# Smaller first loads, three score groups shifted on GpSimd, style products moved into the prologue, and new instruction orders

### What does this kernel compute?

```python
# 0: rotate each group of four features by theta and phi
h = rotate(x, cos(theta), sin(theta), cos(phi), sin(phi))
# 1: adapter with an expert chosen per batch element, then a layer norm
a = gelu(h @ down_W.T + down_b)                       # 32 wide
a = where(valid, a @ expert_W[idx].T + expert_b[idx], a) + domain_emb[idx]
h = layernorm(a @ up_W.T + up_b + h) * ln_gamma + ln_beta
# 2: transformer block, modulated by an embedding of the time step
scale, shift = split(silu(sin_emb(timestep)) @ W_ada + b_ada)
n = layernorm(h) * (1 + scale) + shift
scores = q(n) @ k(n).T / sqrt(8) + bias[b, head]      # 16 heads of 8
p = softmax(where(mask, -inf, scores))
h = n + (p @ v(n)) @ Wo + bo
f = (layernorm(h) * g2 + beta2) @ W1 + b1             # 512 wide
h = h + (f * sigmoid(1.702 * f)) @ W2 + b2
# 3: per-token expert mixture, 8 experts of 512, the best two weighted
sty = relu(relu(subj_emb[id] @ hyp_w1 + ..) @ hyp_w2 @ sty_w1 + ..) @ sty_w2 + sty_b2
m = normalised(h) * (softplus(sty[:D]) + 1e-8) + sty[D:]
y = h + sum_e gate_e(m) * (relu(m @ exp_w1[e] + exp_b1[e]) @ exp_w2[e] + exp_b2[e])
```

### What does the change do?

- The tables "before" and "exp_b1" (96 columns) move out of the first load, `vec_sb`, into the last load of `mat_sb`. The first load on ScalarE's queue ends before the identity and the rotation pattern, which come in a load of their own (`s_ident`) behind the small tables.
- The zeros of the filler products are a constant read with stride 0, so that no memset of `idle` comes ahead of them; there are 24 fillers in place of 34. The products with two columns (`wide`) have 128 columns (`WIDE` 1 to 64).
- In steps 1, 2 and 3, GpSimd subtracts the row's extreme (`shifted`), and ScalarE then takes the exponential of all four heads in one activation (`exps_whole`). The other five steps are as they were.
- The style products and their evictions stand in the prologue, ahead of the queries; `biases` is cut in three parts, the last of which stands behind the first four weight splits.
- The order of calls changes on all engines.

```diff
-WIDE = 1
+WIDE = 64
...
-    ("hyp_b1", 1), ..., ("bv", 1), ("head4", HG),
-    ("before", E * E), ("exp_b1", E * FC))
+    ("hyp_b1", 1), ..., ("bv", 1), ("head4", HG))
...
-MAT, NMAT = table(
-    ("adapt_w", 128), ("rep_a", A), ("down_w", A), ("down_swap", A), ("ident", 128), ("turned", 128),
+MAT, NMAT = table(
+    ("rep_a", A), ("down_w", A), ("down_swap", A), ("adapt_w", 128), ("ident", 128), ("turned", 128),
...
+    ("before", E * E), ("exp_b1", E * FC))
...
-        idle = sb("idle", [128, 512], BF16)
+        zero = nc.const_aps.tensor(0.0, (128, 1), F32).bitcast(BF16)[:, 0:1]
...
+            def shifted(s):
+                b, g = divmod(s, GROUPS)
+                heads = slice(g * HG, (g + 1) * HG)
+                pool.wait_ge(s_max, s * 2 + 2)
+                pool.tensor_tensor(negs[:, b, heads, :], negs[:, b, heads, :], negmax[:, b, heads].unsqueeze(2).to_broadcast([128, HG, S]),
+                                   ALU.subtract).then_inc(s_shift, 1)
...
             constants()
+            masked()
             inverse_root(0, 0)
-            masked()
+            identity()
             inverse_root(1, 0)
-            identity()
-            biases()
             inverse_root(0, 1)
+            biases_loaded()
+            inverse_root(1, 1)
+            biases_split()
+            weights1_low(0)
+            shifted(1)
+            shifted(2)
+            shifted(3)
             weights2_low(0)
-            weights1_low(0)
-            inverse_root(1, 1)
             weights2_low(1)
             weights1_low(1)
+            biases_placed()
             weights1_low(2)
+            inverse_root(2, 0)
...
-                act.dma_start(mat_sb[:, 0:ADA_AT], mats[:, 0:ADA_AT]).then_inc(s_early, 16)
+                act.dma_start(mat_sb[:, 0:IDENT_AT], mats[:, 0:IDENT_AT]).then_inc(s_early, 16)
                 act.dma_start(sml_sb[:, 0:SML_LATE], smls[:, 0:SML_LATE]).then_inc(s_sml, 16)
+                act.dma_start(mat_sb[:, IDENT_AT:ADA_AT], mats[:, IDENT_AT:ADA_AT]).then_inc(s_ident, 16)
...
+            def exps_whole(s):
+                b, g = divmod(s, GROUPS)
+                heads = slice(g * HG, (g + 1) * HG)
+                act.wait_ge(s_shift, up_to(s, SHIFTED))
+                act.activation(probs[:, b, heads, :].rearrange("p h s -> p (h s)"), negs[:, b, heads, :].rearrange("p h s -> p (h s)"),
+                               ACT.Exp, scale=-1.0).then_inc(s_exp, 2)
...
             tables("silu_and_others")
+            subject_out()
             time_sines()
             time_silu()
+            style_first_out()
+            style_second_out()
             tables("natural_log_exp_and_others")
+            style_third_out()
             queries(0, 0)
-            subject_out()
             queries(0, 1)
             queries(0, 2)
+            style_values()
+            values(0)
+            style_exp()
+            style_log()
             queries(0, 3)
-            values(0)
-            style_first_out()
             exps(0)
-            style_second_out()
-            exps(1)
+            queries(1, 0)
+            queries(1, 1)
+            queries(1, 2)
+            exps_whole(1)
             turned_high(0)
-            style_third_out()
-            exps(2)
+            exps_whole(2)
             turned_high(1)
-            style_values()
-            exps(3)
+            exps_whole(3)
+            queries(1, 3)
             turned_high(2)
-            queries(1, 0)
             turned_high(3)
-            style_exp()
-            queries(1, 1)
-            style_log()
-            queries(1, 2)
             values(1)
-            tables("exp_and_others")
-            queries(1, 3)
-            context_turned(0)
             exps(4)
             exps(5)
+            context_turned(0)
+            tables("exp_and_others")
+            exps(6)
...
-                    pe.matmul(region, idle[:, 0:128], idle[:, 0:region.shape[-1]], start=True, stop=True)
+                    pe.matmul(region, zero.to_broadcast([128, 128]), zero.to_broadcast([128, region.shape[-1]]), start=True, stop=True)
...
-            pe.wait_ge(p_idle, 1)
-            filler(P[3][:, :], 11)
+            filler(P[3][:, :], 10)
...
-            filler(P[3][:, :], 11)
-            embedding_products()
             adapter_turn(1)
-            turn_normed(0)
-            masks(0)
             adapter_out(1)
             subject()
-            filler(P[3][:, :], 1)
+            filler(P[3][:, :], 4)
+            style_first()
+            embedding_products()
+            style_second()
+            masks(0)
+            turn_normed(0)
+            masks(1)
+            style_third()
+            masks(2)
             project_k(0)
             project_q(0)
-            masks(1)
-            masks(2)
             project_v(0)
+            style_products()
             scores(0)
-            style_first()
+            turn_normed(1)
             scores(1)
-            style_second()
             scores(2)
```

More of the change, by code:

```diff
@@ L62 @@
     ("b_scale", 1), ("b_shift", 1), ("bq", 1), ("bk", 1), ("g2", 1), ("beta2", 1), ("ln_g", 1), ("ln_b", 1),
-    ("hyp_b1", 1), ("hyp_b2", 1), ("sty_b1", 1), ("sty_g", 1), ("sty_b", 1), ("bv", 1), ("head4", HG),
-    ("before", E * E), ("exp_b1", E * FC))
-MAT, NMAT = table(
-    ("adapt_w", 128), ("rep_a", A), ("down_w", A), ("down_swap", A), ("ident", 128), ("turned", 128),
-    ("W_ada", 2 * D), ("gamma_rows", D), ("beta_rows", D), ("Wq", D), ("Wk", D), ("Wv", D),
-    ("Wo", D), ("sty_w1", SH // 2), ("hyp_w2", SH), ("W1", FF), ("W2", FF), ("router_w", E))
-ADA_AT, QKV_AT, STY_AT, LATE = MAT["W_ada"][0], MAT["Wq"][0], MAT["Wo"][0], MAT["W1"][0]
+    ("hyp_b1", 1), ("hyp_b2", 1), ("sty_b1", 1), ("sty_g", 1), ("sty_b", 1), ("bv", 1), ("head4", HG))
+MAT, NMAT = table(
+    ("rep_a", A), ("down_w", A), ("down_swap", A), ("adapt_w", 128), ("ident", 128), ("turned", 128),
+    ("W_ada", 2 * D), ("gamma_rows", D), ("beta_rows", D), ("Wq", D), ("Wk", D), ("Wv", D),
+    ("Wo", D), ("sty_w1", SH // 2), ("hyp_w2", SH), ("W1", FF), ("W2", FF), ("router_w", E),
+    ("before", E * E), ("exp_b1", E * FC))
+IDENT_AT, ADA_AT, QKV_AT, STY_AT, LATE = MAT["ident"][0], MAT["W_ada"][0], MAT["Wq"][0], MAT["Wo"][0], MAT["W1"][0]
 SML, NSML = table(
@@ L228, in ff_bank @@
             return P[2 if b == 0 and part == 1 else 7][:, part * 256:part * 256 + 256]
-        s_vec, s_x, s_early, s_sml, s_ada, s_qkv, s_sty, s_sml_late, s_mask, s_late, s_out = [
-            sem(n) for n in ("s_vec", "s_x", "s_early", "s_sml", "s_ada", "s_qkv", "s_sty", "s_sml_late", "s_mask", "s_late",
+        s_vec, s_x, s_early, s_ident, s_sml, s_ada, s_qkv, s_sty, s_sml_late, s_mask, s_late, s_out = [
+            sem(n) for n in ("s_vec", "s_x", "s_early", "s_ident", "s_sml", "s_ada", "s_qkv", "s_sty", "s_sml_late", "s_mask", "s_late",
                               "s_out")]
@@ L234, in build @@
         s_w = [sem(f"s_w{e}") for e in range(E)]
-        p_idle, p_ones, p_zero, p_zero_t, p_sty0, p_vones, p_half, p_eps, p_bf, p_mask, p_pick = [
-            sem(n) for n in ("p_idle", "p_ones", "p_zero", "p_zero_t", "p_sty0", "p_vones", "p_half", "p_eps", "p_bf", "p_mask", "p_pick")]
+        p_ones, p_zero, p_zero_t, p_sty0, p_vones, p_half, p_eps, p_bf, p_mask, p_pick = [
+            sem(n) for n in ("p_ones", "p_zero", "p_zero_t", "p_sty0", "p_vones", "p_half", "p_eps", "p_bf", "p_mask", "p_pick")]
         p_idf, p_a, p_t, p_idc, p_valid, p_oh4, p_hot_e, p_hots, p_invalid, p_hot_s, p_picked, p_passed = [
@@ L252, in build @@
         s_q, s_k, s_v, s_qT, s_kbd, s_vh, s_vl = [sem(n) for n in ("s_q", "s_k", "s_v", "s_qT", "s_kbd", "s_vh", "s_vl")]
-        s_score, s_max, s_exp, s_pt, s_hi, s_lo = [sem(n) for n in ("s_score", "s_max", "s_exp", "s_pt", "s_hi", "s_lo")]
+        s_score, s_max, s_shift, s_exp, s_pt, s_hi, s_lo = [sem(n) for n in ("s_score", "s_max", "s_shift", "s_exp", "s_pt", "s_hi", "s_lo")]
         s_cx, s_rsum, s_ctxv, s_tc, s_ctxT, s_z2 = [sem(n) for n in ("s_cx", "s_rsum", "s_ctxv", "s_tc", "s_ctxT", "s_z2")]
@@ L266, in build @@
         LOW_ON_DVE = (1, 3, 5, 7, 9, 11, 13, 15)
+        SHIFTED = (1, 2, 3)
         def up_to(n, mine):
@@ L313, in identity @@
             def identity():
-                pool.wait_ge(s_early, 16)
+                pool.wait_ge(s_ident, 16)
                 pool.tensor_copy(ident_bf[:, :], ident).then_inc(p_bf, 1)
@@ L319, in masked, with biases_loaded @@
                 pool.tensor_scalar(maskneg[:, :], mask_sb[:, :], MASKED, None, ALU.mult).then_inc(p_mask, 1)
-            def biases():
+            def biases_loaded():
                 pool.wait_ge(s_sml_late, 16)
@@ L326, in biases, with biases_split @@
                 pool.tensor_copy(bias_f[:, 128:], sml("rows_rep", PARTS)).then_inc(p_parts, 1)
+            def biases_split():
                 pool.wait_ge(p_parts, 2)
@@ L332, in biases, with biases_placed @@
```

(209 more changed lines are left out.)

6 lines of the change are left out of this document (2 added, 4 removed).

### What does the profiler show before the change?

One profiled execution on the slowest core, in us unless ns is written; L12 is line 12 of the kernel. 1 busy time (PEld: TensorE's weight loads), 2 busy tenths in 40 slices (PEclk: granted clock), 3 DMA queues, 4 the chain that ended last, 5 costly groups with the idle time before them and its releaser, 6 DMA issues.

```text
span 69.6 us, 2081 instructions; the slowest of 8 cores (68.4 to 69.6 us)
## 1 busy us (share of the span) xinstructions
PE 64.2 (92%) x700; PEld 49.9 (72%) x700; DVE 49.7 (71%) x223; ACT 46.1 (66%) x142; POOL 38.5 (55%) x60
## 2 busy tenths in 40 slices
PE   3998999899999899699999999999999999999960
PEld 1334963775568855547896599889799999899950
DVE  5249588893999698559789978466689949508840
ACT  0606238837999979999991227899359899369100
POOL 6200007988999973069979997016835185613200
DMA  0889999999999999800000000000000000100001
GB/s 0 190 173 227 260 307 311 306 348 306 349 314 307 316 339 360 323 12 0 9 0 5 0 0 0 0 9 0 0 14 0 0 0 0 47 0 0 0 0 38
DMA packets 3081, 8.47 MB, mean 122 GB/s; under 512 B 480, under 2 KB 1456, under 8 KB 2816
## 3 DMA queue, kind: packets, MB, share of 16 engines
q1 hardware_dynamic: 2832, 8.02, 37.2%
q10 hardware_dynamic: 240, 0.34, 2.1%
HBM read 8.23 MB, written 0.13 MB: 120 GB/s over the span
## 4 chain that ended last, share of the span: by engine, by line
PE 62%; DVE 13%; ACT 11%; DMA 5%; issue 5%; ACTq 0%; DVEq 0%
PE bank L725 5%; PE bank L895 5%; DMA vec_sb<-in_vecs 5%; PE bank L897 5%; PE bank L896 5%; PE bank L865 5%; PE bank L864 5%; PE bank L866 5%; ACT probs L493 3%; DVE negs L1243 3%; PE bank L612 3%; PE bank L629 2%; DVE pT_low L1252 2%; ACT L422 2%; PE bank L891 2%
## 5 line engine op out<-in xcount | busy, mean ns | idle before, releaser
L533 ACT ACTIVATE hide<-bank,vec_sb 128x128 f32<-128x128 f32 x64 | 17.3, 398 | 5.1 <-PE bank L866 3.7
L372 POOL TENSOR_TENSOR hide_low<-hide 128x512 bf16<-128x512 f32 x8 | 9.3, 1162 | 10.4 <-ACT hide L533 10.4
L612 PE MATMUL bank<-idle 128*128 128x512 bf16 x34 | 11.3, 460 | 1.2 <-DVE idle L1027 1.2
L356 POOL TENSOR_TENSOR rstd<-mv,neghalf 128x1 f32<-128x1 f32 x8 | 4.8, 600 | 12.9 <-DVE mv L1200 12.8
L895 PE MATMUL bank<-w_sb,hide 128*128 128x128 bf16 x64 | 11.7, 219 | 0.0
L897 PE MATMUL bank<-w_sb,hide_low 128*128 128x128 bf16 x64 | 11.7, 219 | 0.0
L896 PE MATMUL bank<-w_low,hide 128*128 128x128 bf16 x64 | 11.6, 217 | 0.0
L865 PE MATMUL bank<-hT,w_low 128*128 128x128 bf16 x60 | 10.7, 218 | 0.0
L864 PE MATMUL bank<-hT,w_sb 128*128 128x128 bf16 x60 | 10.7, 218 | 0.0
L866 PE MATMUL bank<-hT_low,w_sb 128*128 128x128 bf16 x60 | 10.7, 217 | 0.0
L493 ACT ACTIVATE probs<-negs,negmax 128x128 f32<-128x128 f32 x32 | 10.1, 394 | 0.3 <-DVE negmax L1243 0.3
(11 more groups left out here) (207 smaller groups left out, 159.1 us busy)
## 6 DMA issues: line engine op xcount, KB each, us to landing
w_sb<-in_experts SPq DMA_DIRECT2D x8, 512.0 KB, 17.1
bias_sb<-in_bias SPq DMA_DIRECT2D x2, 1024.0 KB, 11.2
mat_sb<-in_mats SPq DMA_DIRECT2D x1, 516.0 KB, 16.2
mat_sb<-in_mats SPq DMA_DIRECT2D x1, 256.0 KB, 5.4
mat_sb<-in_mats ACTq DMA_DIRECT2D x1, 240.0 KB, 3.9
sml_sb<-in_smls SPq DMA_DIRECT2D x1, 203.1 KB, 6.5
mat_sb<-in_mats SPq DMA_DIRECT2D x1, 192.0 KB, 6.0
mat_sb<-in_mats SPq DMA_DIRECT2D x1, 160.0 KB, 6.3
```

What stands on the lines that cost most here:

```text
L372: pool.tensor_tensor(hide_low[:, slot, :], hide[:, slot, :], high(hide[:, slot, :]), ALU.subtract).then_inc(s_hl_pool, 1)
L533: ins = act.activation(hide[:, slot, col], up_bank(n)[:, col], ACT.Relu, bias=vec("exp_b1", e * FC + c, 1))
L612: pe.matmul(region, idle[:, 0:128], idle[:, 0:region.shape[-1]], start=True, stop=True)
```

### What were the times without the change?

| what | us |
|---|---|
| time, median of 3 (lowest to highest) | 71.22 (71.14 to 71.4) |
| the profiled execution's own time | 71.38 |
| its span in the profile, slowest core (all cores) | 69.6 (68.4 to 69.6) |
| TensorE busy, of the span | 64.2 (92%) |
| VectorE busy | 49.7 (71%) |
| ScalarE busy | 46.1 (66%) |
| GpSimd busy | 38.5 (55%) |
| ScalarE busy between 20 and 35 us | 14.4 of 15 |
| GpSimd busy between 25 and 30 us | 1.25 of 5 |

### Faster or slower?

Run time went up by 0.77%.

The changed kernel takes 71.73 us (median of 20 runs, 71.31 to 72.53) against 71.28 us for the kernel before in the same comparison; the ratio is 1.0077, 95% interval 1.0055 to 1.0098. It is 0.8% slower, where 69.2 us was forecast. The profiled execution took 71.68 us; its cores span 67.1 to 69.9 us.

The account below looks back on a forecast made before the run. Bound by a serial chain from the first table's landing to about 15 us, ScalarE's exponentials to about 36 us, TensorE's experts from 40 us; gains of 1.5 + 0.5 = 2.0 us gave 69.2 us, range 68.1 to 70.8.

Parts of the forecast that it names:

- the prologue gains 0.3 to 0.7 us, by a smaller first table and style products in the place of fillers: In the prologue, the first table shrinks to about a third and style products replace fillers: 0.3 to 0.7 us earlier.
- ScalarE saves 2.1 us, and with 0.4 us from the style evictions 1.5 of 2.5 us count: On ScalarE before 40 us, three merged exponential steps save 2.1 us, moved style evictions 0.4 us; only 1.5 us counted.
- the estimated 3.1: On GpSimd, three added subtractions at 1.04 us each, 3.1 us in all, in series between the maxima and the exponentials.
- the change leaves the experts alone: From 40 us TensorE works through the experts without gaps, work left unchanged, so gains before 40 us come off the end.
- The strongest way to a slower time: GpSimd reaches its first subtraction late and ScalarE idles; three waits of 1 us give 71.8 us; chance of slower 0.08.
- the sum of 2.0 us: Total gain forecast for the kernel: 1.5 us from the ScalarE part plus 0.5 us from the prologue.

### Why was the prediction wrong?

**The main cause: TensorE's clock in the prologue.** The forecast took the full clock of the kernel before for granted and added up only work and waits. The change removed what brought the clock up and kept it there, in two places; the first of them costs a wait besides.

- *The late load.* The identity and the rotation pattern now come in a load of their own, and TensorE waits up to 2.4 us for the adapter's matrix, because VectorE stands at that late load ahead of it. On the slowest core the clock then reads 0.50 from 7.5 to 12.5 us. In the profiled execution six of the eight cores (0 to 4 and 6) lost their clock in this way, behind waits of 1.34 to 2.44 us; core 5, with a wait of 0.40 us, kept it. The wait costs about 1 us even where the clock holds: with 13 opening fillers, the cores at full clock ended their prologue at 13.10 to 13.87 us with the late load and at 11.97 to 13.33 us without it.
- *The opening fillers.* Before, eleven fillers started at 1.18 us and ended at 6.05 us on the slowest core, and the products with the chosen expert, TensorE's first real work, started at 5.4 to 6.3 us. Now ten fillers start at 0.76 us and end by 5.2 us. A core that comes out of them at 1.2 GHz and then pauses can stay there: the eight products take 1.94 us in place of 1.08, and with the identity back in ScalarE's first load such a core ended its prologue 2.5 us later than one at full rate (15.40 us against 12.91). In the changed kernel this struck core 7, whose products had to wait until 5.41 us.

**Both are shown, and they do not add.** The identity back in the first load alone gave 71.44 us: the first load is then larger, the products start at 5.0 to 6.2 us, past the end of the fillers, and the second fault struck four cores in place of one. Three more opening fillers alone gave 71.24 us: the cores do their first products at full rate, and two lose it to the late load. Both together gave 69.19 us; on the same chip the kernel before took 71.23 us by the median of its lower seven runs (71.51 us by that of all 13). The time is that of the slowest of eight cores, so a few cores at half rate are enough. The kernel before with nothing but the new opening block took 73.93 us against those 71.51 us.

The Trainium skill, page "TensorE: Matmul & The Clock Gate", section "What's actually happening", says it in a sentence: "the default state is throttled, and activity releases the throttle." The trace agrees: the ten opening fillers of the changed kernel's core 5 took 4.43 us, 0.44 us each on average, and four later ones 1.03 us, 0.26 us each.

**The step "the prologue gains 0.3 to 0.7 us, by a smaller first table and style products in the place of fillers".** This is the step that failed, and it failed in sign. At the slowest core the prologue ended 2.01 us later (15.70 us against 13.69 us), although the first table landed earlier and the products with the chosen expert started at 4.50 us in place of 6.27 us. The forecast named the smaller first table and passed over the new third load on ScalarE's queue, which took 6.14 us to land, for 128 KB. With the identity in the first load and 13 fillers, the prologue ends (`x2T` starts) at 11.97 to 13.33 us over the cores, against 12.48 to 13.69 us before: a gain of 0.36 us on the slowest core, within the forecast 0.3 to 0.7 us. The reason given for it is doubtful even so. Over the cores, the first table took 2.8 to 3.7 us to land with its 72 KB before and 2.0 to 3.0 us with 24 KB in the changed kernel; but with 24 KB and the identity back in ScalarE's first load it took 2.3 to 3.8 us in three executions. So much of the earlier landing hangs on the split of the other load, which has its price. The Trainium skill, page "DMA: Bandwidth & Descriptors", section "Issuing engines are not separate DMA queues", says that transfers started by ScalarE and SyncE run on the same 16 engines and interleave. The trace agrees as far as it goes: from 5.0 to 7.5 us the DMA share is 1.00 of the core's engines, at 264 GB/s.

**The step "ScalarE saves 2.1 us, and with 0.4 us from the style evictions 1.5 of 2.5 us count".** Its size was right, its ground only in part. One exponential of 512 columns took 0.63 us, four of 128 took 1.28, so three steps save 1.95 us of work. With the subtractions taken away the stretch from the first exponential to the first expert took 23.97 us, with them 22.29 us: 1.68 us came off the path. The three subtractions took 3.04 us against the estimated 3.1. The style evictions gave nothing in this stretch, which took 23.96 us before and 23.97 us with the new orders alone. Nor does the chain of the kernel before run through ScalarE's exponentials from 15 us on, as the forecast read it. Up to 24 us it leads mostly through the score products and VectorE's maxima, and exponentials stand on it only at 32.37 and 34.56 us (core 7, pieces of the chain):

```profile
15.64 1.10 PE bank L725 x2
...
19.68 0.29 DVE negs L1243
...
32.37 1.17 ACT probs L493 x4
...
34.56 1.16 ACT probs L493 x4
```

That the gain came all the same is measured with the new orders only; in the old ones the subtractions were not tried.

**The step "the change leaves the experts alone".** It was nearly right. The order of the experts' calls did change, but the stretch behind the first expert's eviction went from 28.2 to 27.9 us.

**The strongest way to a slower time.** It was GpSimd reaching its first subtraction late, which was put at 71.8 us. (Its own terms, three waits of 1 us on top of 69.2 us, make 72.2 us.) The time came out at 71.73 us, but not by that way: GpSimd itself waited 1.46 us for the maxima ahead of it, and the stage gained. That the two numbers are close is luck.

With the clock at full rate the sum of 2.0 us held in its total: 69.19 us was measured with both faults put right, where 69.2 us had been forecast for the change as it stands. That it fits to 0.01 us is luck, as the parts were not all earned as forecast.

**What stays open.** On a core that comes out of the fillers at 1.2 GHz, why one pause keeps it there and another of the same length does not was not settled: with the identity back in the first load and the subtractions taken away, the products took 1.07 us on core 5 and 1.94 us on core 7 of one execution, behind equal fillers and equal pauses:

```profile
5.56 1.07 PE L654 MATMUL bank<-picked,mat_sb 128*128 128x64 f32 x8 [0.38 <-DVE picked L1148]
```
```profile
5.57 1.94 PE L654 MATMUL bank<-picked,mat_sb 128*128 128x64 f32 x8 [0.38 <-DVE picked L1148]
```

Nor is it settled which of the later waits costs the clock: in the changed kernel one of 1.34 us did, and with 13 opening fillers one of 0.97 us did and one of 1.78 us did not. The first load was not weighed by itself: no run had the identity early by any other order of the loads. And the late load alone was not measured in the kernel before: there one product reads 128 columns from column 128 on, across the border of the two loads at column 224, so that the simple split has no valid time.

### What carries over to other kernels?

Filler products are part of the timing, not padding: here they had to last from the first instruction until about the latest moment at which real products could start on any core. Whoever lets them start earlier or takes one away must count that end again. When a load is split to make its first part land sooner, look at who waits for the second part and what stands behind that wait in the same engine's order. And where the time is that of the slowest of eight cores, a fault that strikes a few cores costs in full, and putting right one of two such faults shows almost nothing.

### What did the runs show of the hardware that was not expected?

- The granted clock in the profile can read 1.00 where the products ran at half rate. It does so on every core for at least a part of the opening fillers: ten of them took 3.69 to 4.43 us, against 2.35 us at full rate. The changed kernel's core 7 has a mean clock of 1.000 and a span of 69.3 us, and its chosen-expert products took 1.94 us:

```profile
5.41 1.94 PE L658 MATMUL bank<-picked,mat_sb 128*128 128x64 f32 x8 [0.23 <-DVE picked L1152]
```

  The durations tell the rate more surely: each filler of 512 columns beyond the fourth adds 0.42 us at half rate (ten in 4.43 us, four in 1.91) and 0.22 us at full rate (2.35 and 1.04). The Trainium skill, page "TensorE: Matmul & The Clock Gate", section "Seeing it yourself", says that recorded clock events have been seen to be unreliable on trn2.
- Whether a core gets out of half rate is not told by the length of its pause alone: 0.47 us did no harm on one core, 0.23 us went with half rate on the one above. And a core that passes its first products at full rate can fall later: with the identity back in the first load, a core that had paused for 1.01 us took 1.08 us for them and was at half rate from 8.9 us on.
- A wait of 2.36 us between two products, at full rate on both sides, was followed by half rate only about 2 us after the wait had ended, in the kernel with 13 fillers and the late identity: the pair of products at 8.87 us takes 0.46 us, the fillers at 12.16 us run at half rate. So the stretch that looks slow need not be the one in which TensorE stood idle. On the changed kernel's core 2 the clock fell within the wait of 2.44 us itself.
